# Attention scores: one round of eight tiles per unit in four PSUM banks, in place of two rounds of four

### Which function is being tuned?

```python
def _L0_conv_ref(x, w_qkv, bias_table, w_proj, b_proj, rel_index):
    # B, C, H, W = 4, 32, 64, 64; heads = 4; ws = 8; N = 64; hd = 8; nh = nw = 8
    ...
    q, k, v = (qkv[0], qkv[1], qkv[2])      # (B * nh * nw, heads, N, hd)
    bias = bias_table[rel_index.reshape(-1)].reshape(N, N, heads)
    bias = jnp.transpose(bias, (2, 0, 1))
    attn = jnp.einsum('whnd,whmd->whnm', q, k) * scale + bias[None]
    attn = jax.nn.softmax(attn, axis=-1)
    out = jnp.einsum('whnm,whmd->whnd', attn, v)
    ...
    out = out @ w_proj.T + b_proj
    return jnp.transpose(out, (0, 3, 1, 2))
...
x = x + _L0_conv_ref(_ln_c(x), ...)
t = _to_tokens(x)
t = t + _L0_ffn_ref(_ln_t(t), ...)
...                                           # three more layers of the same build
```

### Which lines change?

The first and second half of a unit's scores become one set of eight products without a wait between them. Image b writes into bank b, so that each of the four groups of rows has a bank of its own; even units use columns 0 to 255 of the four banks, odd units columns 256 to 511. The scores of unit u now wait for the addition of unit u - 1 in place of u - 2. The addition reads 256 columns of each of four banks in place of two whole banks. The scores of a chunk's second and third unit now stand wholly ahead of the next chunk's queries and keys, where the halves stood on both sides.

```diff
-            def scores(u, odd):
+            def scores(u):
 
                 w, p = divmod(u, NPAIR)
-                if odd:
-                    pe.wait_ge(sem("a_half"), u + 1)
-                elif u >= 2:
-                    pe.wait_ge(sem("a_add"), u - 1)
-                elif u == 1:
+                if u:
+                    pe.wait_ge(sem("a_add"), u)
+                else:
                     pe.wait_ge(sem("a_bias_sb"), 4)
-                if p == 0 and not odd:
+                if p == 0:
                     pe.wait_ge(sem("a_qe"), w + 1)
                     pe.wait_ge(sem("a_ka"), HEADS // 2 * (w + 1))
                     pe.wait_ge(sem("a_kd"), HEADS // 2 * (w + 1))
                 k = km[w % 2].rearrange("p (w c) -> p w c", w=NWX)
-                for b in (odd, 2 + odd):
-                    r = slice(b * C, (b + 1) * C)
-                    for w2 in range(2):
+                at = u % 2 * HEADS * N
+                for w2 in range(2):
+                    for b in range(B):
+                        r = slice(b * C, (b + 1) * C)
                         wx = 2 * p + w2
-                        mm = nc.tensor.matmul(bank[2 * (u % 2) + b // 2][w2 * N:(w2 + 1) * N, b % 2 * HEADS * N:(b % 2 + 1) * HEADS * N],
+                        mm = nc.tensor.matmul(bank[b][w2 * N:(w2 + 1) * N, at:at + HEADS * N],
                                               qt[w % 2][r, wx * N:(wx + 1) * N], k[r, wx, :], start=True, stop=True)
-                mm.then_inc(sem("a_sc" if odd else "a_half"), 1)
+                mm.then_inc(sem("a_sc"), 1)
...
                 if u < UNITS:
-                    scores(u, 0)
+                    scores(u)
                 if u == 0:
                     tokens(0)
                 if w + 1 < NCH and p in (1, 2):
                     (queries, keys)[p - 1](w + 1)
-                if u < UNITS:
-                    scores(u, 1)
                 if 4 <= u < UNITS + 4:
                     values(u - 4)
...
-                    dve_pair = psum[:, 2 * (u % 2) * CH:2 * (u % 2 + 1) * CH]
-                    nc.vector.tensor_tensor(sc[u % 4].rearrange("p (w c) -> p w c", w=NPAIR), dve_pair.rearrange("p (w c) -> p w c", w=NPAIR),
-                                            bias_nm[:, :].unsqueeze(1).to_broadcast([128, NPAIR, HEADS * N]), ALU.add).then_inc(sem("a_add"), 1)
+                    at = u % 2 * HEADS * N
+                    nc.vector.tensor_tensor(sc[u % 4].rearrange("p (b c) -> p b c", b=B),
+                                            psum[:, 0:4 * CH].rearrange("p (b c) -> p b c", b=B)[:, :, at:at + HEADS * N],
+                                            bias_nm[:, :].unsqueeze(1).to_broadcast([128, B, HEADS * N]), ALU.add).then_inc(sem("a_add"), 1)
```

### Where does the old version spend its time?

One profiled execution on the slowest core, in us unless ns is written; L12 is line 12 of the kernel. 1 busy time (PEld: TensorE's weight loads), 2 busy tenths in 40 slices (PEclk: granted clock), 3 DMA queues, 4 the chain that ended last, 5 costly groups with the idle time before them and its releaser, 6 DMA issues.

```text
span 690.5 us, 14747 instructions
## 1 busy us (share of the span) xinstructions
PE 557.9 (81%) x6407; PEld 306.4 (44%) x6407; DVE 389.6 (56%) x601; ACT 329.0 (48%) x482; POOL 233.8 (34%) x175
## 2 busy tenths in 40 slices
PE   6797999999888695986699168962899469999865
PEld 2384655555543533643545164441123134444353
DVE  3725677777726866377757973367976300000675
ACT  4505566666766835057637741642344400002771
POOL 3604344444464000523049242401866401111400
PEclk9755899999999887999789779985899869999997
DMA  9410000000010000000000000089100798000003
GB/s 365 150 47 0 3 2 3 2 3 2 3 48 0 2 0 2 3 1 1 1 1 0 0 2 0 1 155 270 62 1 2 137 195 182 2 2 2 1 1 122
DMA packets 5680, 30.69 MB, mean 44 GB/s; under 512 B 720, under 2 KB 720, under 8 KB 3920
## 3 DMA queue, kind: packets, MB, share of 16 engines
q1 hardware_dynamic: 5616, 29.74, 16.3%
HBM read 10.46 MB, written 2.10 MB: 18 GB/s over the span
## 4 chain that ended last, share of the span: by engine, by line
PE 59%; DVE 17%; ACT 10%; DMA 6%; issue 3%; SPq 3%; POOL 1%; DVEq 0%; POOLq 0%; ACTq 0%
PE psum L1464 10%; PE psum L322 5%; PE psum L331 5%; PE psum L187 4%; DMA arena<-xn 4%; PE psum L195 3%; ACT rs L218 3%; PE psum L821 3%; PE psum L350 3%; SPq L1446 2%; PE psum L1224 2%; DVE xn L234 2%; PE psum L270 2%; PE psum L355 2%; PE psum L549 2%
## 5 line engine op out<-in xcount | busy, mean ns | idle before, releaser
L234 DVE TENSOR_TENSOR xn<-psum,rs 128x512 f32<-128x512 f32 x56 | 38.7, 691 | 151.7 <-ACT rs L220 151.6
L532 POOL TENSOR_TENSOR arena<-arena,small 128x1024 f32<-128x1024 f32 x32 | 60.8, 1902 | 94.7 <-DVE small L501 94.7
L1464 PE MATMUL psum<-arena,w_sb 128*32 128x512 f16 (+3 forms) x1232 | 76.7, 392 | 15.5 <-DMA arena<-dft_sb 10.9
L187 PE MATMUL psum<-x_sb,ep 128*128 128x512 f32 x128 | 67.4, 619 | 5.8 <-DMA x_sb<-in_x 5.8
L195 PE MATMUL psum<-sq,ep 128*128 128x512 f32 x128 | 67.4, 608 | 2.7 <-ACT sq L212 2.7
L496 DVE TENSOR_TENSOR arena<-psum,bias_nm 128x1024 f32<-128x1024 f32 x32 | 39.1, 1223 | 40.4 <-PE psum L322 40.4
L212 ACT ACTIVATE sq<-psum 128x512 f32<-128x512 f32 x64 | 37.5, 587 | 48.8 <-PE psum L187 48.8
L1464 PEld LDWEIGHTS psum<-arena,w_sb 128*32 128x32 f16 x1232 | 35.5, 99 | 56.7 <-issue 16.5
L429 ACT ACTIVATE arena<-arena 128x1024 f32<-128x1024 f32 x32 | 33.9, 1058 | 35.8 <-POOL arena L532 35.3
L218 ACT ACTIVATE rs<-psum,ep 128x512 f32<-128x512 f32 x64 | 43.7, 683 | 13.7 <-PE psum L195 13.6
L1474 ACT ACTIVATE dft_sb<-psum,lp 128x512 f32<-128x512 f32 x8 | 5.5, 688 | 86.0 <-PE psum L1464 86.0
(11 more groups left out here) (272 smaller groups left out, 1196.8 us busy)
## 6 DMA issues: line engine op xcount, KB each, us to landing
arena<-xn SPq DMA_DIRECT2D x8, 1024.0 KB, 17.3
arena<-dft_sb SPq DMA_DIRECT2D x7, 537.8 KB, 10.0
arena<-dft_sb SPq DMA_DIRECT2D x7, 535.2 KB, 9.4
w_sb<-in_w SPq DMA_DIRECT2D x9, 256.0 KB, 4.1
lp<-in_late SPq DMA_DIRECT2D x1, 2211.0 KB, 17.0
x_sb<-in_x SPq DMA_DIRECT2D x4, 512.0 KB, 5.8
arena<-in_rel SPq DMA_DIRECT2D x1, 2048.0 KB, 11.2
out<-x_sb SPq DMA_DIRECT2D x4, 512.0 KB, 2.7
```

Of the source, the lines that this page charges most:

```text
L187: nc.tensor.matmul(bank[j % 4], e_("centre"), ch(x_sb, j), start=True, stop=True).then_inc(sem("ln_cen"), 1)
L234: nc.vector.tensor_tensor(dst(j), src(bank[j % 4]), src(ch(rs, j % 4)), ALU.mult).then_inc(sem("ln_xn"), 1)
L532: nc.gpsimd.tensor_tensor(s, s, a_mx[:, 16 * (u % 4):16 * (u % 4) + 16].unsqueeze(2).to_broadcast([128, 16, N]), ALU.subtract).then_inc(se ...
L1464: mm = nc.tensor.matmul(bank[4 + j % 4][b * C:(b + 1) * C, first * W:last * W], w[:, (dy * 2 + a) * C:(dy * 2 + a + 1) * C], img[:, y + fi ...
```

### How long did it take before?

| | |
|---|---|
| median of 3 runs | 686.99 us (683.66 to 691.56) |
| profiled execution's own time | 692.36 us |
| its span | 690.5 us |
| mean granted TensorE clock | 0.886 |
| PE, DVE, ACT, POOL busy, of the span | 81%, 56%, 48%, 34% |
| 46 to 70 us: PE busy, granted clock | 20.18 of 24.00 us, 0.57 |
| 100 to 130 us: PE busy, granted clock | 29.23 of 30.00 us, 1.00 |
| 100 to 130 us: DVE, ACT, POOL busy | 21.50, 21.04, 13.15 us |
| score products (L322) | 512 records, 45.7 to 186.1 us |
| addition of the bias (L496) | 32 times 1.22 us |
| maximum (L501) | 32 times 1.22 us |

### What happened to the run time?

The edit saved 2.7% of the run time.

The changed kernel took 665.85 us (median of 4 runs, 662.95 to 672.45) against 689.27 us for the kernel before (4 runs, 683.66 to 692.76). The ratio is 0.9727, with a 95% interval from 0.9665 to 0.9788: 2.7% faster, 18.8 us by the ratio; the two medians are 23.4 us apart. The profiled execution took 662.95 us.

The account below looks back on a forecast made before the run. The prediction took TensorE to bound the attention, with VectorE nearly a second bound: 687 us less 18 for the removed second rounds plus 3 for VectorE gives 672 us, range 665 to 681.

Parts of the forecast that it names:

- TensorE bounds the attention: Attention: the chain of waits runs almost wholly over TensorE, busy 29.23 of 30 us between 100 and 130 us.
- Eight products cost about 0.70 us in place of two rounds of 0.64 and 0.66: Scores of each unit: one round of about 0.70 us, 0.6 us less, or 0.5 where queries or keys stood between.
- the many small tiles of another stage: Evidence for tiles side by side: 576 records of about 0.588 us in 18.4 us, some 18 in flight.
- 17 to 19 us saved on TensorE's path: Attention scores: 0.5 to 0.6 us less per unit over 32 units, all on TensorE's path.
- 2 to 4 us taken off because VectorE would be nearly a second bound: Attention: VectorE near 15.5 us per chunk against TensorE's about 16, so the gain shrinks by 2 to 4 us.
- VectorE's loop: VectorE's work in attention: 7 us or a little more per two units, near 15.5 us per chunk of four.
- 0.7 us of room: Scores' new wait: 2.04 us of older units' values and transposes hides the 1.22 us addition, if VectorE starts at once.
- The way to the other side: Scores wait outright for late additions in most units, some 1.2 us against 0.6 saved: about 706 us; slower, chance 0.05.

### Why was the prediction right in its direction and size, and which step missed?

**The main cause is that a unit's score products take one round of TensorE where they took two that waited for one another.** A chunk of four units went from 17.59 to 15.00 us at full clock. With only the two rounds and their places in the order put back, and the new banks, halves and stricter wait kept, a chunk took 17.60 us and the kernel 691.72 us beside 689.81 us for the kernel before (ratio 1.0011, 0.9956 to 1.0066). About half of the gain is tiles side by side: with the eight products sent to only four tiles, back to back (so that half of each unit's scores was overwritten), they took 1.02 us in place of 0.62, a chunk 16.32 us and the kernel 677.14 us. The other half is the wait and the drain between the rounds and the second place in the order, which were not separated.

**TensorE bounds the attention: right.** It was busy 58.38 of 60 us from 85 to 145 us before, and 59.09 after. That is why time taken from it came through.

**Eight products cost about 0.70 us in place of two rounds of 0.64 and 0.66: right in kind, a little too dear.** They took 0.62 us in the chain. The forecast took the many small tiles of another stage, 18 records in flight, as evidence that eight tiles run at once, and they did. Four tiles in a round that nothing waits for took 0.59 us, so four tiles more cost 0.03 us, about 7 ns each (two records each). The Trainium skill, page "TensorE: Matmul & The Clock Gate", section "Measured speedup vs the span model", gives about 4 ns for each further tile; this trace agrees in size.

**17 to 19 us saved on TensorE's path: a little too small.** The forecast took off 0.5 to 0.6 us per unit; the mean at full clock is 2.59 / 4 = 0.65 us. It had missed that the scores beside the queries would fit wholly under the wait for the addition to x_sb (VectorE adds a finished chunk's output to x), which takes them off the path altogether. From the first addition to x_sb to the last projection the stage went from 108.63 to 94.78 us (199.05 - 90.42 and 175.63 - 80.85), 13.85 us less, and the same within 0.02 us in a second pair of traces. The first two chunks, from the end of the bias products to that first addition, went from 44.67 and 39.44 us in two traces to 34.49 and 34.22, 7.7 us less in the mean. Together that is 21.5 us; 0.65 us in each of 32 units would be 20.8. Part of the 7.7 us is clock: between 55 and 60 us it was 0.56 and 0.53 in the two traces before and 1.00 in the two after. No run separates that part. The whole kernels differ by 18.8 us by the ratio of 0.9727, by 23.4 us between the medians, and by 21.7 us by the ratio of a second measurement (0.9686 of 689.81).

**2 to 4 us taken off because VectorE would be nearly a second bound: wrong.** This is the step that failed: nothing had to be taken off. It is 3 of the 6 us from the forecast 672 to the measured 666 us; the rest is mainly the terms above. The forecast's gain was 15 us (18 less 3) where 19 to 23 were measured. It started from 687 us where the kernel before, measured again, took 689.27; that hid 2.3 us of the miss in the time, which is luck.

The forecast summed VectorE's loop (maximum, subtraction, exponential, reciprocal, division, the next additions) to 15.5 us per chunk, beside 16 for TensorE. Neither figure holds. Its own 7 us or a little more per two units make 14 us or a little more, and its own gain of 2.2 us off a chunk of 17.59 leaves 15.4. The chunk took 15.00 us, so VectorE's sum was too long: VectorE was busy for 50.01 of 60 us, 12.5 of each 15.0, and the reciprocals kept its divisions waiting for 4.2 us in all in these 60 us, 0.9 us at the longest. TensorE never stood at the scores for it in this stretch. Holding the scores back by one VectorE operation of 1.22 us more left a chunk at 15.01 us and the kernel at 667.35 us.

The forecast set the addition's 1.22 us against 2.04 us of values and transposes, and so found 0.7 us of room. It left out that each unit of a chunk also has one projection between its scores and the next: queries, keys, values or output, 1.12, 1.06, 1.08 and 0.88 us in the chain of waits. From the end of one set of scores to the start of the next there are 2.8 to 3.3 us, and the addition is over 1.3 to 2.0 us before it is needed (at the tightest 90.91 against 92.22 us). Where the projection is missing, once near the start, the room was 0.6 us (addition over at 64.88, scores at 65.52), as the forecast had it for all.

The Trainium skill, page "TensorEngine Tiling (Array Packing)", section "PSUM Bottleneck", warns that after a speedup by tiling the copies out of PSUM may become the limit. In this trace they don't yet: VectorE is idle for 10 of 60 us.

**The way to the other side, the addition exposed in most units for 706 us: did not happen in the full chunks.** Between the first set of scores and the last TensorE did not stand for an addition at all in the changed kernel. With the maximum awaited too, it stood 0.80, 1.58, 0.71, 0.75 and 0.59 us at the second to sixth set, and briefly at the last ones, where values and transposes or the projections are missing; the median was still 667.35 us.

**A new wait that the forecast left out.** Unit 0 used banks 0 and 1 before and could start while VectorE still read the bias products out of banks 2 and 3. Now it writes all four banks and stands 2.40 us for the bias. Its cost by itself was not isolated; TensorE's later idle time in front of the second chunk's keys product fell from 3.42 to 1.39 us, so part of the 2.40 is only moved.

The Trainium skill, page "TensorEngine Tiling (Array Packing)", section "Gotcha 1: PSUM Pressure", says that different row tiles must not access one PSUM bank at the same time. That gives a reason for the bank per image, and for the wait between the rounds of the kernel before, where two images shared a bank. No run here shows it, since no kernel without that separation was run.

### What carries over to other kernels?

Where one engine is busy for nearly the whole of a stage, look for groups of small products that the code makes wait for one another because of where their outputs lie. Here each group of rows got a bank of its own, with halves of the banks in turn, and the wait went, at the price of less buffering. That price was nothing in the full chunks, where the bound engine has 2.8 to 3.3 us of other work between two sets and the read it must wait for takes 1.22 us. Whether the old layout would have worked without the wait was not tried. Before taking something off for a second engine that gets close, measure its slack: delay what it releases by one operation and see if the period moves.

### What did the runs show of the hardware that I had not expected?

- Sixteen float32 records of 32 x 64 tiles with 256 columns took 0.62 us on eight tiles and 1.02 us on four, same instructions otherwise. Packing more tiles into a round was almost free, 0.03 us for four; waiting between two rounds of four cost 0.64 + 0.04 + 0.66 us where 1.02 did without the wait.
- An addition that reads a quarter of 1024 columns from each of four banks took the same 1.222 us as one that reads two whole banks.
- The half clock (1.2 GHz) at the start of the attention lasted until about 60 us in one execution of the kernel before and past 70 us in another, 5.2 us of difference between two runs of one program. In the trace with the longer half clock the granted clock was 0.78 between 50 and 55 us, where TensorE was busy for only 2.75 of 5 us; it fell to 0.56 and 0.50 and stayed there although TensorE was busy for 4.91 of 5 us from 60 to 65 and again from 65 to 70 us. In the other it was 0.53 from 55 to 60 us, with TensorE busy for 4.75 of 5 us, and 1.00 from 60 us on.
